# Layernorms on VectorE with the guard inside fused operations, transposes by tile in a bank of their own, and one unit of the first layer's maxima moved

## The chip, the core and the metric

The kernel runs on one core of a Trainium2 chip. The core has TensorE (matrix products, PE in the rows, with its weight loads listed apart as PEld), VectorE (DVE), ScalarE (ACT), GpSimd (POOL) and SyncE (SP, which issues the loads and stores). Each works through its own queue of instructions in order, and they are tied together by semaphores. TensorE writes into PSUM, which has eight banks of 128 x 512 fp32; the other engines read it from there. The metric is the device time of one execution in microseconds, and less is better. About 0.2% either way is what a measurement of this kernel can tell from no change.

## The reference

Two transformer blocks run one after the other on x (2 sequences of 512 rows, 128 features) with a context of 154 rows per sequence.

```python
# block L0: cross-attention, 16 heads of 8
probs = softmax((x @ Wq + bq) * SCALE @ (xf @ Wk + bk).T)      # by head
out = (probs @ (xf @ Wv + bv)) @ Wo + bo
h = (out - mean(out)) * rsqrt(var(out) + 1e-5) * ln_g + ln_b   # layernorm 0
x = x + out + gelu(h @ W1 + b1) @ W2 + b2
# block L1, 16 heads of 64
x = attn(ln(x, g1, b1), ln(x, g1, b1), ...) + x                # layernorm 1, self-attention
x = attn(ln(x, g2, b2), context, ...) + x                      # layernorm 2, cross-attention
x = geglu(ln(x, g3, b3), ...) + x                              # layernorm 3
```

## The kernel before

Rows of x lie in eight tiles of 128 rows, four for each sequence b. Work is written out by hand for each engine; the order of a queue is the order in which the code calls its functions, and there is no scheduler. Matrix products of the second block are done as three products of rounded parts (`three`); those of the first block run in fp32 or on rounded parts.

**First layer, attention.** The 16 heads of 8 features lie in four "steps" n of four heads for each sequence, each head in a row group of 32 partitions. A softmax here needs the largest score of each query first. So TensorE forms scores twice. `maxima0(n, k)` forms one **unit** of scores with queries as rows (four products of 24 rows, line 446), into a bank taken from the two ST banks in turn by `claim`, and VectorE reduces it to maxima (line 1803 for n up to 4, line 1808 behind). `turn0(n)` transposes the step's maxima (line 480), and VectorE subtracts them from the queries (`less_maxima0`, line 1818). `scores0(n, u)` then forms the scores with keys as rows (lines 511 and 514), ScalarE takes exponentials of them (line 1451 or 1453), and `weigh0(n, c)` multiplies them with the values in two parts (lines 534 and 540). The loop over n = 0 to 3 weaves step n's scores, step n - 1's weighing and step n + 1's maxima together in this order:

```python
weigh0(n - 1, 0); scores0(n, 0, 1); maxima0(n + 1, 1); weigh0(n - 1, 1)
scores0(n, 2); maxima0(n + 1, 2); scores0(n, 3); maxima0(n + 1, 3); scores0(n, 4)
maxima0(n + 2, 0); turn0(n + 1)        # then the next n; behind n = 3 comes to_queries0(0, 0)
```

`hold(count, dst)` (line 395) issues count fp32 products of zeros with 256 columns, two matmul instructions each, whose result nobody reads.

**Layernorm (n, b)**, n = 0 to 3 for the four of the reference and b for the sequence. VectorE takes statistics (`statistics`: lines 1838, 1841) and adds the guard 1e-5 to the variance (line 1844). ScalarE forms rsqrt as exp(-0.5 ln v) (`root`, lines 1496 and 1497, or `root_last`, 1686 and 1687). One step of Newton follows in four small operations (lines 1853 to 1856) and then one operation for each tile (line 1858) writes (x - mean) * rstd into XC, which shares its memory with xnT. One semaphore increment stands behind the last tile. `turn(n, b)` on TensorE waits for it and transposes four tiles (line 580), and ScalarE's `scale_features` reads them (lines 1508, 1511). (0, 0), (1, 0) and the two halves of (3, 1) run on VectorE as told; (0, 1), (1, 1), (2, 0), (2, 1) and (3, 0) have their Newton step and tile operations on GpSimd (`normal`).

**Where (0, 0) and (1, 0) stand.** Around (0, 0) TensorE does scores0(5, 0 and 1), a unit of maxima, hold(3), turn(0, 0), weigh0(5, 0), then hidden(0) (line 597, the product with W1) and second(0) (line 613). Around (1, 0) it does scores0(6, 1), hold(2), scores0(6, 2), maxima0(7, 2), weigh0(6, 0), turn(1, 0), weigh0(6, 1) and then `project_leading(0)` (line 735), with which the second layer starts. turn(1, 0) takes its bank from the two M banks in turn (`claim_m`), where maxima0(7, 2) stands just ahead of it. PV and DEN are two further banks; PV holds sequence 1's first weighing until ScalarE copies it out (`copy_half0(1, 0)`, semaphore `cp0_done`). turn(0, 0) writes DEN.

Of the kernel before, what the change touches and what calls it, by code (L numbers as in the profile page):

```python
# [8 lines left out]
B = 2  # L9
N = 512  # L10
NT = B * N // P
TB = N // P
# [9 lines left out]
EPS = 1e-5  # L22
# [9 lines left out]
ALU = mybir.AluOpType  # L32
# [3 lines left out]

COL = dict(bq0=0, bk0=4, nq0=8, nk0=9, ln_g=10, ln_b=11, b1=12, g1=16, c1=17, g2=18, c2=19, g3=20, c3=21, bp=22, low=30, bv0=31, tile=32, ones=36)
NCOL = 37

# [3 lines left out]
def build(nc, a, out):  # L43
    ctx = ExitStack()
    with ctx:
# [201 lines left out]

        apart = {("b0", 0), ("o", 0, 0), ("t", 0, 0)}

        def half_bank(key):  # L250


            if key in apart:
                return DEN[:, :]
            if key in three_ring:
                return wide[three_ring[key]][:, 0, :]
            return M[side[key]][:, :] if key in side else ST[ring[key]][:, 0, :]
# [65 lines left out]
        def exponentials_count(g, c, h=1):  # L323


            return 2 * (TB * g + c) + h + 1

        def queries_of(half):
# [6 lines left out]
        def _(pe):  # L335
# [207 lines left out]
            def to_queries0(b, s):  # L543

                pe.wait_ge(cp0_done, 2 * b + s + 1)
                if b == 0:
                    claim(("n0", b, s), mul0_done, 2 * b + s + 1)
                elif s == 1:
                    pe.wait_ge(mul0_done, 2 * b + s)
                u = queries0_bank(b, s)  # L550
                for qt in range(TB):
                    at = b * N + qt * P
                    ins = pe.transpose(u[:, qt * P:(qt + 1) * P], AT[:, 5 + s, at:at + P], ident[:, :])
                ins.then_inc(tn0_full, 1)
# [20 lines left out]
            def turn(n, b, among_maxima=True):  # L575

                pe.wait_ge(xc_done[n], b + 1)
                u = claim_half(("t", n, b), *((xn_done[n], b + 1) if n == 0 else (full_done1[n - 1], b + 1)), among_maxima)
                for t in range(TB):
                    ins = pe.transpose(u[:, t * P:(t + 1) * P], XC[:, TB * b + t, :], ident[:, :])  # L580
                ins.then_inc(t_done[n], 1)
# [59 lines left out]
            for n in range(TB):  # L641
                if n > 0:
                    weigh0(n - 1, 0)
                else:
                    hold(HOLD0, bank(("turn0", 0))[:, 1, :])
                scores0(n, 0, 1)
                maxima0(n + 1, 1)
                if n > 0:
                    weigh0(n - 1, 1)
                else:  # L650
                    pe.wait_ge(full_done, 6)
                    hold(HOLD0, PV)
                scores0(n, 2)
                maxima0(n + 1, 2)
                scores0(n, 3)
                maxima0(n + 1, 3)
                scores0(n, 4)
                if n < TB - 1:
                    maxima0(n + 2, 0)
                if n < TB - 1:  # L660
                    turn0(n + 1)
# [21 lines left out]
            maxima0(6, 0, 1)  # L683
            hold(3, DEN)
            turn(0, 0)
# [521 lines left out]
        def _(pool):  # L1207
# [108 lines left out]
            def add_bias(n, name, b, half=None):  # L1316

                if n == 1:
                    pool.wait_ge(xc_done[1], b + 1)
                first, count = rows_of(b, half)  # L1320
                for t in range(first, first + count):
                    ins = pool.tensor_tensor(X[:, t, :], X[:, t, :], rows[:, ROW[name], :], ALU.add)  # L1322
                ins.then_inc(bias_done[n], 1)
# [15 lines left out]
            for g in range(NPAIR):  # L1339
                if g == 2:  # L1340
                    normal(0, 1, O)
                    add_first(1)
                    pool.wait_ge(xc_done[0], B)
                    pool.wait_ge(resid_done, B)
# [56 lines left out]
        def _(act):  # L1401
# [91 lines left out]
            def root(n, b):  # L1493

                act.wait_ge(var_done[n], b + 1)
                link(act.activation(lnv[:, :, :], mv[:, :, 1:2], ACT.Ln))
                act.activation(rstd[:, :, :], lnv[:, :, :], ACT.Exp, scale=-0.5).then_inc(rs_done[n], 1)
# [183 lines left out]
            def root_last(half):  # L1681
# [3 lines left out]
                act.wait_ge(var_done[3], half + 2)  # L1685
                link(act.activation(lnv[:, s, :], mv[:, s, 1:2], ACT.Ln))
                act.activation(rstd[:, s, :], lnv[:, s, :], ACT.Exp, scale=-0.5).then_inc(rs_done[3], 1)
# [65 lines left out]
        def _(dve):  # L1753
# [79 lines left out]
            def statistics(n, src, b, part=None):  # L1833
# [6 lines left out]
                for t in range(count):  # L1840
                    ins = dve.bn_aggr(mv[:, s + t, :], st6[:, s + t, :])
                link(ins)
                v = mv[:, s:s + count, 1:2]
                dve.tensor_scalar(v, v, EPS, None, ALU.add).then_inc(var_done[n], 1)

            def layernorm(n, src, b, part=None):
# [5 lines left out]

                link(dve.tensor_tensor(k, r, r, ALU.mult))
                link(dve.tensor_tensor(k, k, v, ALU.mult))
                link(dve.tensor_scalar(k, k, -0.5, 1.5, ALU.mult, ALU.add))
                link(dve.tensor_tensor(r, r, k, ALU.mult))
                for t in range(count):
                    ins = dve.tensor_scalar(XC[:, first + t, :], src[:, first + t, :], mv[:, s + t, 0:1], rstd[:, s + t, 0:1],  # L1858
                                            ALU.subtract, ALU.mult)
                ins.then_inc(xc_done[n], 1)  # L1860

# [397 lines left out]
```

## Time and profile before

| | us |
|---|---|
| three runs, median (lowest to highest) | 436.43 (435.84 to 436.69) |
| the profiled execution, device time | 436.55 |
| its span, first to last instruction | 434.7 |
| TensorE busy in the span | 416.4 (96%) |
| VectorE / ScalarE / GpSimd busy | 269.5 / 246.9 / 228.4 |

The profile's chain of waits starts at the last instruction and goes back, at each step to whatever released it, so that a piece in it is time that ends the kernel later. The timeline gives instructions in order of time, with the idle time ahead of one in brackets and what released it. TensorE's matmuls are pipelined, so their busy share is no measure of how full the engine is.

### The profile page before, as it was taken

To read this page: it belongs to the slowest core of one execution; us is meant where nothing else is said; L and a number is where in the kernel's file an instruction comes from. 1 tells how busy PE (TensorE), PEld (TensorE's weight loads), DVE (VectorE), ACT (ScalarE), POOL (GpSimd) and SP (SyncE) were. 2 spreads that over 40 slices of the span, in tenths; PEclk is the share of its full clock that TensorE was granted. 3 is DMA by queue.
4 is the path that set the end of the run, shared out by engine and by line. 5 is a ranking of instruction groups with operands and counts; after the bars stand their busy time and mean duration, and the time that the engine had idled before them with its cause. 6 is when DMAs were issued, how large, how long until landed. Compare 5 with 4: busy or idle time off the path is not lost.

```text
span 434.7 us, 7112 instructions
## 1 busy us (share of the span) xinstructions
PE 416.4 (96%) x2652; PEld 278.1 (64%) x2652; DVE 269.5 (62%) x502; ACT 246.9 (57%) x547; POOL 228.4 (53%) x245
## 2 busy tenths in 40 slices
PE   8999999999999999999999999999889899999897
PEld 5644664576655766565666586555669667766597
DVE  2676836686884667557766745804965665566354
ACT  3855465565558465565565506647743777486333
POOL 5688101037884699346664547667332746566010
PEclk9999999999999999999999999999999999999999
DMA  7700000000000100000000100002001000000001
GB/s 240 248 2 2 2 2 0 2 0 2 0 2 1 38 2 0 2 0 2 0 2 0 50 8 32 2 0 75 0 2 48 2 0 2 2 1 2 0 2 48
DMA packets 8145, 8.89 MB, mean 20 GB/s; under 512 B 560, under 2 KB 6384, under 8 KB 8112
## 3 DMA queue, kind: packets, MB, share of 16 engines
q1 hardware_dynamic: 8112, 8.45, 6.2%
q8 instruction: 21, 0.34, 0.3%
q14 instruction: 12, 0.10, 0.1%
HBM read 7.92 MB, written 0.52 MB: 19 GB/s over the span
## 4 chain that ended last, share of the span: by engine, by line
PE 81%; DVE 11%; ACT 4%; issue 2%; POOL 1%; POOLq 0%
PE PV L813 13%; PE ST L782 11%; PE ST L401 6%; PE M L759 4%; PE ST L784 4%; PE ST L859 2%; ACT PT L1579 2%; PE ST L933 2%; PE ST L735 2%; DVE maxw L1983 2%; PE DEN L827 2%; PE ST L905 2%; PE ST L961 2%; PE ST L737 2%; PE M L846 2%
## 5 line engine op out<-in xcount | busy, mean ns | idle before, releaser
L1941 DVE TENSOR_REDUCE maxw<-M 128x1 f32<-128x512 f32 x128 | 83.8, 688 | 35.1 <-PE M L759 34.7
L1361 POOL TENSOR_TENSOR psums<-psums,PT 128x1024 f32<-128x1024 f32 x32 | 76.5, 2390 | 2.5
L1357 POOL TENSOR_TENSOR psums<-PT 128x1024 f32<-128x1024 f32 x16 | 38.2, 2388 | 74.0 <-ACT PT L1532 73.8
L782 PE MATMUL ST<-R 64*128 64x512 f32 x384 | 71.8, 400 | 0.5 <-DVE R L1977 0.5
L813 PE MATMUL PV<-PT,V 128*64 128x512 f32 x256 | 58.7, 599 | 0.0
L1380 POOL TENSOR_TENSOR PT<-PT,maxw 128x512 f32<-128x512 f32 x32 | 34.6, 1082 | 44.7 <-DVE maxw L1990 44.7
L782 PEld LDWEIGHTS ST<-R 64*128 64x128 f32 x384 | 46.5, 184 | 17.2 <-issue 11.5
L759 PE MATMUL M<-R 64*128 64x512 f32 x128 | 55.8, 447 | 0.0
L1579 ACT ACTIVATE PT<-ST,maxw 128x154 f32<-128x154 f32 x96 | 36.0, 394 | 19.8 <-DVE maxw L1983 19.6
L1532 ACT ACTIVATE PT<-ST 128x512 f32<-128x512 f32 x64 | 34.5, 595 | 9.6 <-PE ST L784 9.4
L813 PEld LDWEIGHTS PV<-PT,V 128*64 128x64 f32 x256 | 16.9, 136 | 35.3 <-issue 35.2
L1535 ACT ACTIVATE PT<-ST 128x1024 f32<-128x1024 f32 x32 | 32.8, 1026 | 10.4 <-PE ST L784 8.7
L784 PE MATMUL ST<-mrows,onesr 64*128 64x512 f32 x128 | 36.9, 391 | 0.0
L1322 POOL TENSOR_TENSOR X<-X,rows 128x128 f32<-128x128 f32 x24 | 10.4, 462 | 39.0 <-DVE xnT L1858 38.9
L1541 ACT ACTIVATE AT<-PV 128x512 f32<-128x512 f32 x16 | 9.6, 599 | 35.9 <-PE PV L813 35.9
L759 PEld LDWEIGHTS M<-R 64*128 64x128 f32 x128 | 22.9, 183 | 8.4 <-DVE maxw L1941 4.1
L905 PE MATMUL ST<-R,xh 128*128 128x308 f32 x96 | 23.2, 325 | 2.2 <-ACT PT L1579 1.2
L1983 DVE TENSOR_REDUCE maxw<-ST 128x4 f32<-128x616 f32 x24 | 18.8, 788 | 9.9 <-PE ST L905 9.8
L1522 ACT ACTIVATE R<-ST 128x1024 fp32r<-128x1024 f32 x16 | 16.4, 1026 | 13.4 <-PE ST L747 13.4
L1935 DVE TENSOR_TENSOR R<-ST,R 128x1024 fp32r<-128x1024 f32 x16 | 19.6, 1224 | 5.9 <-ACT R L1522 5.9
L784 PEld LDWEIGHTS ST<-mrows,onesr 64*128 64x128 f32 x128 | 21.3, 184 | 2.6 <-DVE mrows L1949 0.2
L1949 DVE TENSOR_TENSOR mrows<-M,cols 128x512 fp32r<-128x512 f32 x16 | 11.1, 691 | 17.5 <-PE M L771 17.3
(310 smaller groups left out, 889.9 us busy)
## 6 DMA issues: line engine op xcount, KB each, us to landing
Wo<-in_wo SPq DMA_DIRECT2D x2, 512.0 KB, 6.4
xnT<-in_xT SPq DMA_DIRECT2D x2, 256.0 KB, 3.2
psums<-in_sel SPq DMA_DIRECT2D x1, 512.0 KB, 6.4
X<-in_x SPq DMA_DIRECT2D x1, 512.0 KB, 7.7
w<-in_w SPq DMA_DIRECT2D x2, 256.0 KB, 7.9
PT<-in_wq SPq DMA_DIRECT2D x1, 512.0 KB, 8.5
PT<-in_wk SPq DMA_DIRECT2D x1, 512.0 KB, 8.6
PT<-in_wv SPq DMA_DIRECT2D x1, 512.0 KB, 7.8
```

The costliest lines, as they stand in the source:

```text
L759: pe.matmul(claim_m()[:, :], r[head(h), 0, c * P:(c + 1) * P], r[head(h), 1, :], start=True, stop=True).then_inc(m_full, 1)
L782: return pe.matmul(u[:, h, :], R[head(h), g % 3, part_k, 1, k], R[head(h), g % 3, part_q, 0, :], start=(n == 0), stop=False)
L784: return pe.matmul(u[:, h, :], onesr[head(h), :], mrows[head(h), g % 2, :], start=False, stop=True)
L813: ins = pe.matmul(PV[head(h), :], V[:, b * TB + c, (2 * j + h) * HD:(2 * j + h + 1) * HD], PT1[:, g % 2, c, h, :], start=(c == 0), stop=(c ...
L905: ins = pe.matmul(u[:, v, 0:2 * S], x[:, q], GX[c % 4][:, w, v, :], start=(n == 0), stop=(n == 2))
L1357: ins = pool.tensor_tensor(u, p[:, 0], p[:, 1], ALU.add)
L1361: ins = pool.tensor_tensor(u, u, p[:, c], ALU.add)
L1380: pool.tensor_tensor(p[:, :, 0:S1], p[:, :, 0:S1], inv.to_broadcast([P, 4, S1]), ALU.mult)
L1532: act.activation(PT1[:, g % 2, c, h], bank(("st", g, c))[:, h, :], ACT.Exp, scale=HD ** -0.5).then_inc(att.exp, 1)
L1535: act.activation(PT1[:, g % 2, c], bank(("st", g, c))[:, :, :], ACT.Exp, scale=HD ** -0.5).then_inc(att.exp, 2)
L1579: ins = act.activation(PX[:, c % 2, qt, k, 0:S], u[:, k // 2, (k % 2) * S:(k % 2 + 1) * S], ACT.Exp, bias=nmax[:, c % 2, qt, k:k + 1], acc ...
L1941: dve.tensor_reduce(maxw[:, g % 2, 0, at:at + 1], take()[:, :], AX, ALU.max, negate=True).then_inc(m_free, 1)
```

## The change

1. In the loop of the first layer, maxima0(n + 1, 2) goes ahead of weigh0(n - 1, 1), right behind maxima0(n + 1, 1).
2. In the layernorms that VectorE normalises, the operation that adds the guard to the variance is gone; ScalarE's Ln gets the guard as its bias (a new column of `cols`), and Newton's step is three scalar_tensor_tensor operations, one of which adds the guard again.
3. For n = 0 and 1 each tile of XC on VectorE has its own increment, and turn waits tile by tile. The waits of the other users count accordingly.
4. turn(1, 0) writes PV, and waits for cp0_done; to_queries0(1, 0), the next to write PV, waits until ScalarE has read the turned tiles.
5. hold(3) ahead of turn(0, 0) becomes hold(2).

```diff
-        apart = {("b0", 0), ("o", 0, 0), ("t", 0, 0)}
+        apart = {("b0", 0): DEN, ("o", 0, 0): DEN, ("t", 0, 0): DEN, ("t", 1, 0): PV}
...
+        def normal_count(n, b, t=TB - 1):
+            return b + 1 if n >= 2 else t + 1 if b == 0 else TB + 1
+        def by_vector(n, b):
+            return n == 3 and b == 1 or n < 2 and b == 0
...
             def turn(n, b, among_maxima=True):
-                pe.wait_ge(xc_done[n], b + 1)
+                pe.wait_ge(xc_done[n], normal_count(n, b, 0))
...
+                if (n, b) == (1, 0):
+                    pe.wait_ge(cp0_done, 3)
                 for t in range(TB):
+                    pe.wait_ge(xc_done[n], normal_count(n, b, t))
                     ins = pe.transpose(u[:, t * P:(t + 1) * P], XC[:, TB * b + t, :], ident[:, :])
...
-                maxima0(n + 1, 1)
+                maxima0(n + 1, 1, 2)
...
                 scores0(n, 2)
-                maxima0(n + 1, 2)
                 scores0(n, 3)
...
-            hold(3, DEN)
+            hold(2, DEN)
             turn(0, 0)
...
-                link(act.activation(lnv[:, :, :], mv[:, :, 1:2], ACT.Ln))
+                if by_vector(n, b):
+                    link(act.activation(lnv[:, :, :], mv[:, :, 1:2], ACT.Ln, bias=cols[:, COL["eps"]:COL["eps"] + 1]))
...
                     ins = dve.bn_aggr(mv[:, s + t, :], st6[:, s + t, :])
+                if by_vector(n, b):
+                    ins.then_inc(var_done[n], 1)
+                    return
...
-                link(dve.tensor_tensor(k, r, r, ALU.mult))
-                link(dve.tensor_tensor(k, k, v, ALU.mult))
-                link(dve.tensor_scalar(k, k, -0.5, 1.5, ALU.mult, ALU.add))
-                link(dve.tensor_tensor(r, r, k, ALU.mult))
+                link(dve.scalar_tensor_tensor(k, r, -0.5, r, ALU.mult, ALU.mult))
+                link(dve.scalar_tensor_tensor(k, v, EPS, k, ALU.add, ALU.mult))
+                link(dve.scalar_tensor_tensor(r, k, 1.5, r, ALU.add, ALU.mult))
...
-                ins.then_inc(xc_done[n], 1)
+                    if n < 2 or t == count - 1:
+                        ins.then_inc(xc_done[n], 1)
```

TensorE in the loop, n = 1, from scores0(1, 0 and 1) to scores0(1, 4), before; the products of 128x154 on ST are units of maxima, and PV is weigh0(0, 1):

```order
L511 MATMUL M<-R 128x512 [waits exp0_done,less0]
L511 MATMUL M<-R 128x512 [waits exp0_done]
L446 MATMUL ST1<-R 128x154 [waits m0_free,split0_done]
L446 MATMUL ST1<-R 128x154 x3
L540 MATMUL PV<-PT,psums 128x512 [waits exp0_done]
L511 MATMUL M<-R 128x512 [waits exp0_done]
L446 MATMUL ST0<-R 128x154 [waits less0,split0_done]
L446 MATMUL ST0<-R 128x154 x3
L511 MATMUL M<-R 128x512 [waits exp0_done]
L446 MATMUL ST1<-R 128x154 [waits m0_free,split0_done]
L446 MATMUL ST1<-R 128x154 x3
L514 MATMUL DEN<-R 128x512 [waits k0d_done,exp0_done]
```

The same stretch now, on the same engine:

```order
L520 MATMUL M<-R 128x512 [waits exp0_done,less0]
L520 MATMUL M<-R 128x512 [waits exp0_done]
L455 MATMUL ST1<-R 128x154 [waits m0_free,split0_done]
L455 MATMUL ST1<-R 128x154 x3
L455 MATMUL ST0<-R 128x154 [waits less0]
L455 MATMUL ST0<-R 128x154 x3
L549 MATMUL PV<-PT,psums 128x512 [waits exp0_done]
L520 MATMUL M<-R 128x512 [waits exp0_done] x2
L455 MATMUL ST1<-R 128x154 [waits m0_free,split0_done]
L455 MATMUL ST1<-R 128x154 x3
L523 MATMUL DEN<-R 128x512 [waits k0d_done,exp0_done]
```

The unit in the other ST bank has moved ahead of the weighing, and scores0(1, 2) and (1, 3) now follow each other directly.

VectorE in layernorm (0, 0), from the aggregated statistics (mv) to the tiles in xnT, before; R is less_maxima0(5), which stands between:

```order
L1803 TENSOR_REDUCE maxw<-ST0 128x2x2 [waits m0_full]
L1803 TENSOR_REDUCE maxw<-ST1 128x2x2 [waits m0_full]
L1803 TENSOR_REDUCE maxw<-ST0 128x2x2 [waits m0_full]
L1826 RECIPROCAL inv0<-ST1 128x32 [waits tn0_full]
L1829 TENSOR_TENSOR AT<-ST1,inv0 128x16x16 [waits inv0_done]
L1808 TENSOR_REDUCE maxw<-M 128x2 [waits m_full] x2
L1818 TENSOR_TENSOR R<-ST0,R 128x512 [waits t0_full]
L1826 RECIPROCAL inv0<-ST1 128x32 [waits tn0_full]
L1829 TENSOR_TENSOR AT<-ST1,inv0 128x16x16 [waits inv0_done]
L1808 TENSOR_REDUCE maxw<-M 128x2 [waits m_full] x6
```

And now:

```order
L1819 TENSOR_REDUCE maxw<-ST0 128x2x2 [waits m0_full]
L1819 TENSOR_REDUCE maxw<-ST1 128x2x2 [waits m0_full]
L1819 TENSOR_REDUCE maxw<-ST0 128x2x2 [waits m0_full]
L1842 RECIPROCAL inv0<-ST1 128x32 [waits tn0_full]
L1845 TENSOR_TENSOR AT<-ST1,inv0 128x16x16 [waits inv0_done]
L1824 TENSOR_REDUCE maxw<-M 128x2 [waits m_full] x2
L1834 TENSOR_TENSOR R<-ST0,R 128x512 [waits t0_full]
L1842 RECIPROCAL inv0<-ST1 128x32 [waits tn0_full]
```

The operation on mv is gone, and three operations stand between the root and the tiles in place of four.

TensorE around turn(1, 0) (ident, xnT), from scores0(6, 2) to `project`'s later half, before; PT, V and PT, psums are the two parts of weigh0(6):

```order
L514 MATMUL ST0<-R,recw 128x512 [waits k0d_done,exp0_done]
L446 MATMUL M<-R 128x154 [waits m_free,split1_done]
L446 MATMUL M<-R 128x154 x3
L534 MATMUL DEN<-PT,V 32x512 [waits w2_read,cp0_done,exp0_done]
L534 MATMUL DEN<-PT,V 32x512 x3
L580 MATMUL M<-ident,xnT 128x128 [waits m_free,xc_done1]
L580 MATMUL M<-ident,xnT 128x128 x3
L540 MATMUL DEN<-PT,psums 128x512 [waits exp0_done]
L735 MATMUL ST1<-xh,Wq 128x512 [waits xn_done1,exp0_done,split_k1,split_q1]
L735 MATMUL ST1<-xh,Wq 128x512
L737 MATMUL ST1<-xh,Wk 128x512 x2
L446 MATMUL M<-R 128x154 [waits xfull0_done,m_free,split1_done]
L446 MATMUL M<-R 128x154 x3
```

And now:

```order
L523 MATMUL ST0<-R,recw 128x512 [waits k0d_done,exp0_done]
L455 MATMUL M<-R 128x154 [waits m_free,split1_done]
L455 MATMUL M<-R 128x154 x3
L543 MATMUL DEN<-PT,V 32x512 [waits w2_read,cp0_done,exp0_done]
L543 MATMUL DEN<-PT,V 32x512 x3
L594 MATMUL PV<-ident,xnT 128x128 [waits xc_done1,cp0_done]
L594 MATMUL PV<-ident,xnT 128x128 [waits xc_done1] x3
L549 MATMUL DEN<-PT,psums 128x512 [waits exp0_done]
L748 MATMUL ST1<-xh,Wq 128x512 [waits xn_done1,exp0_done,split_k1,split_q1]
L748 MATMUL ST1<-xh,Wq 128x512
L750 MATMUL ST1<-xh,Wk 128x512 x2
L455 MATMUL M<-R 128x154 [waits m_free,split1_done]
L455 MATMUL M<-R 128x154 x3
```

The transposes write PV; their wait for the maxima's bank (m_free) is gone, a wait for cp0_done has come in, and each has its own wait on the tiles.

## Rows read from the trace of the kernel before

**Rows 1.** The page's chain that ended last: shares of the span by engine.

```profile
PE 81%; DVE 11%; ACT 4%; issue 2%; POOL 1%; POOLq 0%
```

**Rows 2.** Chain in order of time, loop step n = 1: start us, us, what.

```profile
28.10 1.52 DVE maxw L1803 x2
...
29.75 0.63 PE ST L480 x4
30.38 0.99 PE PV L534 x8
```

**Rows 3.** Timeline of steps 1 and 3: start, us, engine, line, operation, [idle before].

```profile
26.03 0.45 PE L446 MATMUL ST<-R 24*128 24x154 f32 x4
...
26.45 1.12 PE L540 MATMUL PV<-PT,psums 128*128 128x512 f32 x2
...
26.65 0.80 DVE L1803 TENSOR_REDUCE maxw<-ST 128x4 f32<-128x616 f32 x1 [0.83 <-PE ST L446]
...
27.70 0.49 PE L511 MATMUL M<-R 28*128 28x512 f32 x1
...
27.85 0.53 PE L446 MATMUL ST<-R 24*128 24x154 f32 x4
...
28.10 2.23 DVE L1803 TENSOR_REDUCE maxw<-ST 128x4 f32<-128x616 f32 x3 [0.65 <-PE ST L446]
...
28.30 0.50 PE L514 MATMUL DEN<-R 128*128 128x512 f32 x1
...
38.61 1.08 ACT L1451 ACTIVATE PT<-M 128x512 f32<-128x512 f32 x2 [0.40 <-PE M L511]
...
40.17 0.16 PEld L534 LDWEIGHTS DEN<-PT,V 128*32 128x32 f32 x8 [0.17 <-issue]
```

**Rows 4.** Timeline of layernorm (0, 0) and turn(0, 0).

```profile
51.12 0.17 DVE L1844 TENSOR_SCALAR mv<-mv 128x4 f32<-128x4 f32 x1
51.20 0.68 DVE L1818 TENSOR_TENSOR R<-M,R 128x512 fp32r<-128x512 f32 x1
...
51.80 0.16 DVE L1853 TENSOR_TENSOR lnv<-rstd 128x4 f32<-128x4 f32 x1
...
52.48 1.94 ACT L1453 ACTIVATE PT<-ST 128x1024 f32<-128x1024 f32 x2 [0.71 <-PE ST L511]
...
52.55 1.56 PE L395 MATMUL DEN<-work 128*128 128x256 f32 x6
52.60 1.11 DVE L1858 TENSOR_SCALAR xnT<-psums,mv,rstd 128x128 f32<-128x128 f32 x4
...
54.48 0.16 PEld L534 LDWEIGHTS PV<-PT,V 128*32 128x32 f32 x8 [0.17 <-ACT PT L1453]
```

**Rows 5.** VectorE's groups by form: out<-in xcount | busy, mean ns of one | idle.

```profile
L1964 DVE SCALAR_TENSOR_TENSOR recw<-recw,cols,work 128x512 fp32r<-128x512 f32 x2 | 1.5, 750 | 0.1
```

**Rows 6.** Timeline of layernorm (1, 0), turn(1, 0) and the start of the second layer.

```profile
67.53 0.17 DVE L1844 TENSOR_SCALAR mv<-mv 128x4 f32<-128x4 f32 x1
...
69.15 0.16 PEld L534 LDWEIGHTS DEN<-PT,V 128*32 128x32 f32 x8 [0.23 <-ACT PT L1453]
69.17 1.12 DVE L1858 TENSOR_SCALAR xnT<-X,mv,rstd 128x128 f32<-128x128 f32 x4
...
70.83 0.63 PE L580 MATMUL M<-ident,xnT 128*128 128x128 f32 x4 [0.61 <-DVE maxw L1808]
...
72.53 0.70 PE L735 MATMUL ST<-xh,Wq 128*128 128x512 f32 x2 [0.21 <-ACT xh L1508]
```

**Rows 7.** Timeline of the last layernorm, (3, 1), second half.

```profile
411.24 7.38 PE L961 MATMUL ST<-Wo,AT 128*128 128x128 f32 x64 [1.02 <-DVE AT L2139]
...
418.75 3.74 PE L991 MATMUL PV<-V,AT 128*128 128x128 f32 x32
...
421.39 0.60 DVE L1858 TENSOR_SCALAR xnT<-X,mv,rstd 128x128 f32<-128x128 f32 x2
```

**Rows 8.** Busy time by stretch: engine us (count), PEclk the granted clock, DMA share, GB/s.

```profile
55.00:73.00 18.00, 17.03 (x100) 9.86 (x93) 8.65 (x30) 11.06 (x16) 1.70 (x4) 1.00 0.00 1
```

More of the change, by code:

```diff
@@ L34 @@
 AX = mybir.AxisListType.X
-COL = dict(bq0=0, bk0=4, nq0=8, nk0=9, ln_g=10, ln_b=11, b1=12, g1=16, c1=17, g2=18, c2=19, g3=20, c3=21, bp=22, low=30, bv0=31, tile=32, ones=36)
-NCOL = 37
+COL = dict(bq0=0, bk0=4, nq0=8, nk0=9, ln_g=10, ln_b=11, b1=12, g1=16, c1=17, g2=18, c2=19, g3=20, c3=21, bp=22, low=30, bv0=31, tile=32, ones=36, eps=37)
+NCOL = 38
 ROW = dict(bo0=0, b20=1, bo1=2, bo2=3, bf=4)
@@ L246, in bank @@
             return wide[three_ring[key]] if key in three_ring else ST[ring[key]]
-        apart = {("b0", 0), ("o", 0, 0), ("t", 0, 0)}
+        apart = {("b0", 0): DEN, ("o", 0, 0): DEN, ("t", 0, 0): DEN, ("t", 1, 0): PV}
         def half_bank(key):
             if key in apart:
-                return DEN[:, :]
+                return apart[key][:, :]
             if key in three_ring:
@@ L547, in to_queries0 @@
                     claim(("n0", b, s), mul0_done, 2 * b + s + 1)
+                elif s == 0:
+                    pe.wait_ge(full_done1[0], 1)
                 elif s == 1:
@@ L1318, in add_bias @@
                 if n == 1:
-                    pool.wait_ge(xc_done[1], b + 1)
+                    pool.wait_ge(xc_done[1], normal_count(1, b))
                 first, count = rows_of(b, half)
@@ L1342, in _ @@
                     add_first(1)
-                    pool.wait_ge(xc_done[0], B)
+                    pool.wait_ge(xc_done[0], normal_count(0, 1))
                     pool.wait_ge(resid_done, B)
@@ L1495, in root @@
                 act.wait_ge(var_done[n], b + 1)
-                link(act.activation(lnv[:, :, :], mv[:, :, 1:2], ACT.Ln))
+                if by_vector(n, b):
+                    link(act.activation(lnv[:, :, :], mv[:, :, 1:2], ACT.Ln, bias=cols[:, COL["eps"]:COL["eps"] + 1]))
+                else:
+                    link(act.activation(lnv[:, :, :], mv[:, :, 1:2], ACT.Ln))
                 act.activation(rstd[:, :, :], lnv[:, :, :], ACT.Exp, scale=-0.5).then_inc(rs_done[n], 1)
@@ L1685, in root_last @@
                 act.wait_ge(var_done[3], half + 2)
-                link(act.activation(lnv[:, s, :], mv[:, s, 1:2], ACT.Ln))
+                link(act.activation(lnv[:, s, :], mv[:, s, 1:2], ACT.Ln, bias=cols[:, COL["eps"]:COL["eps"] + 1]))
                 act.activation(rstd[:, s, :], lnv[:, s, :], ACT.Exp, scale=-0.5).then_inc(rs_done[3], 1)
@@ L2232 @@
     cols[::16, COL["ones"]] = 1
+    cols[:, COL["eps"]] = EPS
     rows = np.stack([get(n) for n in ("L0_xattn_bo", "L0_xattn_b2", "L1_xattn_bo1", "L1_xattn_bo2", "L1_xattn_bf")])
```

## The prediction

> **What bounds the kernel now.** I read the chain of waits first. TensorE has 81% of it and VectorE 11% [rows 1], so an edit on VectorE is worth something only where TensorE's queue stands still for it, and the question at each edit is who ends the wait there. The reader should look at three places and at the end. In the first layer's loop the chain leaves TensorE once in each step: two reductions of maxima, 28.10 to 29.62, and only then turn0 at 29.75, followed by weigh0 at 30.38 [rows 2]. The timeline shows why: VectorE is done with the step's first reduction at 27.45 and sits idle for 0.65 us until the next unit of scores arrives, and then has three in a row [rows 3]. At layernorm (0, 0) the statistics, the root, Newton's step and the tiles follow each other, with TensorE filling its wait by hold [rows 4]. At layernorm (1, 0) the transposes wait 0.61 us, and not for the tiles but for a reduction of maxima [rows 6]. In the last layernorm TensorE is never the one that waits [rows 7].
>
> **The change part by part.** The sum is made against the profiled execution, 436.55 us with a span of 434.7; it lies 0.12 above the median of the runs shown, 436.43.
>
> *The moved unit.* It adds nothing, but moves four loads and four products ahead of the second half of the weighing, so that and the two scores behind it start later by some d. A pair of scores and a unit in the other row groups took 0.42 us until the next product over all rows (26.03 to 26.45), and a score with a unit that follows in its own row group took 0.60 (27.70 to 28.30) [rows 3]. With the second unit added, the first stretch becomes like the second, so d is about 0.18 us. That is nearly free: scores0(1, 3) already stood until 27.70, since it waited for the exponential that frees its bank, and scores0(1, 2), with d, starts then too. So the third unit is still complete at 27.85 + 0.53 = 28.38. What changes is VectorE: the reduction of the moved unit falls into its idle 0.65 us, and the last one that turn0 needs starts 0.17 behind 28.38, the lag from 26.48 to 26.65, at 28.55 and not at 28.86. It takes 0.76 (half of the chain's 1.52), ends at 29.31 and not at 29.62, and turn0 follows 0.31 us earlier. The bounds: if the moved unit costs what a unit takes alone, 0.45 [rows 3], the gain is 0.31 - 0.27 = 0.04; if the idle 0.65 goes altogether, 0.65. I take 0.31, as it uses the lags of the same step. Steps 0, 1 and 2 have this form: 0.93. In step 3 no turn0 follows but to_queries0(0, 0), and then weigh0(3, 0) at 40.17, which also needs two exponentials that end at 38.61 + 1.08 = 39.69. They start later by d, so they end at 39.87, and weigh0 can follow 0.06 later, the lag from 54.42 to 54.48 at the next place [rows 4]: 40.17 - 39.93 = 0.24. What is late next in this step is ScalarE. Together 1.17 us.
>
> *Layernorm (0, 0).* Taking out the guard's operation saves 0.17 us and a gap of 0.03 ahead of both the root and less_maxima0(5), which stands behind it on VectorE. Newton's four operations step by (52.60 - 51.80) / 4 = 0.20 us; three make 0.60 and not 0.80. The new operation is not in the trace at this size. The nearest rows are a two-tensor operation of 0.16 on four columns and of 0.68 on 512 [rows 4], and a scalar_tensor_tensor of 0.75 on 512 [rows 5]: so it takes between 0.16 and 0.16 + 0.07 = 0.23 us, and I take the lower. The tiles would end 0.40 earlier, and with one hold less (1.56 for three, so 0.5 each) turn(0, 0) would be 0.2 + 0.5 = 0.7 earlier. That is not what arrives. weigh0(5, 0), next in TensorE's queue, started at 54.48 behind ScalarE's exponentials, which end at 52.48 + 1.94 = 54.42 [rows 4]; they come forward only by the 0.20 of less_maxima0, and scale_features stands behind them on ScalarE. So the place gives 0.20; Newton's step, the waits by tile and the hold give nothing here, as the exponentials cover them. Bounds: 0 if the root or the exponentials do not come forward, 0.7 if something I have not seen lets weigh0 go with the transposes.
>
> *Layernorm (1, 0).* The guard goes (0.20, since two reductions behind it on VectorE move up by as much), and one operation of Newton's (0.20): the tiles start at 68.80 in place of 69.17 and the last ends at 69.92. weigh0(6, 0) started at 69.15 after 0.23 us of waiting for an exponential that stands behind the root on ScalarE [rows 6]; it comes forward by the root's 0.20 to 68.95 and takes about 1.0, like the one at 30.38 [rows 2]. The transposes then start at about 69.95, with three tiles long done and the fourth just done. Before they started at 70.83, held by the M bank: its reduction stands behind the tiles on VectorE. That makes 0.88 us, and it arrives: project_leading at 72.53 had waited for ScalarE's scaling of exactly these tiles [rows 6]. PV must have been copied by then; that copy stands on ScalarE ahead of the exponential for weigh0(6, 1), and weigh0(6, 0) covers it. Bounds: 0.37 if the new bank and the waits by tile bring nothing, 0.88 + 0.23 = 1.11 if the exponential's wait goes too.
>
> *Layernorm (3, 1).* Its two halves shorten by 0.4 each and bring nothing. TensorE is in out_last from 411.24 to 418.62 and in last_product from 418.75 to 422.49, while the second half's tiles are done at 421.99 [rows 7]. The waits added to the other turns are for counts reached already, and the maxima's units in rows 3 carry such waits with no gap; nothing.
>
> The sum: 1.17 + 0.20 + 0.88 = 2.25 us, so a span of 432.45 and a time of 434.30 for an execution like the profiled one, or 434.2 against the median. After the third place TensorE is the bound until the end and every later wait hangs on it, so I expect no loss on the way.
>
> **The rivals.** *The moved unit is held by the array.* scores0(n, 0 and 1) and the moved unit use the same two row groups. If its loads had to wait for them to end, d would be 0.45 rather than 0.18, and a step would bring 0.04 (the bound above), step 3 nothing: 0.12 + 0.20 + 0.88 = 1.20, a time of 435.3. Against it: at 27.85 products of such a unit run while a score of 0.49 that began at 27.70 is in flight [rows 3]. This is a rule of the Trainium skill (TensorE: Matmul & The Clock Gate, The mechanism): weight loads overlap matmuls in flight only where the row group differs. Taken strictly it would give this rival's 435.3, the rows give 434.2, and the trace bears it out only in part. Chance 0.15.
>
> *TensorE's clock falls.* One hold less and up to 0.5 us of standing behind turn(0, 0) (0.7 less the 0.20 that arrive) leave TensorE emptier just there, and the granted clock drops from 2.4 to 1.2 GHz. This would be the slower case. In the stretch from 55 to 73 us TensorE is busy for 17.03 us at a granted clock of 1.00 [rows 8]; at the lower level the same work adds up to that much again. If half of the stretch is lost it adds 8.5 us, so 434.3 + 8.5 = 442.8; from 2.25 us on it eats the whole gain. Against it: the stretch has an idle place of 0.61 us ahead of 70.83 [rows 6], at 1.00 before and after it, and the change takes that one away. The Trainium skill (TensorE: Matmul & The Clock Gate, Why this matters for your kernels) has the rule behind it: an idle TensorE goes back to half rate. Chance 0.04.
>
> *The gain does not reach the end.* Something later could keep its own time, a load or GpSimd's sums. The DMA share in the middle is 0.00 [rows 8], and all later work hangs on TensorE, so this is unlikely: 436.4, chance 0.06.
>
> **How the numbers follow.** The forecast has 0.75, the held unit 0.15, the gain that gets lost 0.06, the clock 0.04. The likeliest is 434.2. The upper end of the range takes in the held unit (435.3), with layernorm (1, 0) at a lower value than mine: 435.3 + 0.4 = 435.7. The lower end: 0.45 in each of three steps, 0.24, 0.5 at (0, 0) and 1.11 make 3.2, so 433.2 against the median. The lost gain and the clock stay out. Faster by over 0.2% means under 435.56: nearly all of the forecast and some two thirds of the held unit, 0.85. Within 0.2%: 0.10. Slower: 0.05. The 0.2% is about what a measurement of this kernel can tell from no change.
>
> **What would show it.** In the profile after, VectorE's reductions in the loop stand in two pairs with little idle between, and turn0(2) starts about 0.6 us earlier than 29.75 (two steps). weigh0(5, 0) still waits for ScalarE, and turn(0, 0) is done before it. turn(1, 0) starts as weigh0(6, 0) ends, 2.2 us earlier than 70.83, and TensorE does not wait for maxima there. From then on every row stands 2.2 us earlier, to the last. I am wrong if turn0 moves by under 0.1 us for each step of the loop, if turn(1, 0) waits for cp0_done, or if the shift behind turn(1, 0) is no longer there in the last rows.

## The result, and the profile after

| | before | after |
|---|---|---|
| median of four runs each (lowest to highest), us | 436.27 (435.84 to 436.69) | 434.05 (433.38 to 434.63) |
| the profiled execution, device time, us | 436.55 | 434.26 |
| its span, us | 434.7 | 432.4 |
| TensorE's granted clock in it | 1.00 | 1.00 |

The ratio is 0.9947, with a 95% interval from 0.9935 to 0.996: faster by 2.2 us. The forecast was 434.2.

All of the change but the last layernorm's arithmetic sits between 19 and 71 us of the span, and TensorE's first turn0 is the last row ahead of it. That row stands at 19.12 before and at 19.41 after: this execution was 0.29 us late already in its start-up, which the change doesn't touch. So the rows are counted from the first turn0 on. In the table each place is the start of TensorE's first instruction there, except aggr (VectorE's first aggregated statistics of layernorm (0, 0)) and second_out (VectorE's first operation on the output of second(0), the start of layernorm (1, 0)).

| us from turn0(0) | turn0(1) | turn0(2) | turn0(3) | weigh0(3, 0) | aggr | turn(0, 0) | weigh0(5, 0) | hidden(0) | second_out | turn(1, 0) | project_leading(0) | out_last |
|---|---|---|---|---|---|---|---|---|---|---|---|---|
| before | 5.35 | 10.63 | 15.91 | 21.05 | 31.59 | 34.83 | 35.36 | 36.36 | 46.37 | 51.71 | 53.41 | 392.12 |
| after | 4.92 | 9.82 | 14.72 | 19.63 | 30.09 | 32.68 | 33.63 | 34.62 | 44.63 | 49.17 | 50.90 | 389.61 |
| gained by then | 0.43 | 0.81 | 1.19 | 1.42 | 1.50 | 2.15 | 1.73 | 1.74 | 1.74 | 2.54 | 2.51 | 2.51 |

At turn(0, 0) 2.15 us are gained and 0.42 of it is gone again one instruction later, at weigh0(5, 0). From project_leading on, the 2.51 stay to out_last, and 0.07 come to them in the last layernorm, behind that row. With 0.29 lost at the start 2.29 are left, and the span shows 2.3.

The page's chain by engine, after (it answers to [rows 1]):

```profile
PE 82%; DVE 9%; ACT 5%; issue 2%; POOL 1%; DMA 1%; SPq 0%; POOLq 0%
```

VectorE has 9% of the chain where it had 11%. The same chain in order of time, loop step n = 1 (it answers to [rows 2]):

```profile
28.28 0.81 DVE maxw L1819
29.23 0.63 PE ST L489 x4
29.86 1.00 PE PV L543 x8
```

One reduction is left between TensorE's third unit and turn0, where there were two. The timeline of that step (it answers to [rows 3]):

```profile
25.89 0.68 PE L455 MATMUL ST<-R 24*128 24x154 f32 x8
26.50 1.13 PE L549 MATMUL PV<-PT,psums 128*128 128x512 f32 x2
26.51 1.51 DVE L1819 TENSOR_REDUCE maxw<-ST 128x4 f32<-128x616 f32 x2 [0.82 <-PE ST L455]
27.55 0.50 PE L520 MATMUL M<-R 28*128 28x512 f32 x2
27.89 0.35 PE L455 MATMUL ST<-R 24*128 24x154 f32 x4
28.28 1.60 DVE L1819 TENSOR_REDUCE maxw<-ST 128x4 f32<-128x616 f32 x2 [0.27 <-PE ST L455]
29.23 0.63 PE L489 MATMUL ST<-ident,maxw 128*128 128x128 f32 x4 [0.19 <-DVE maxw L1819]
```

VectorE's four reductions stand in two pairs (the fourth is the first unit of the step after next), with 0.27 us of idle between them in place of 0.65. The eight products of two units together take 0.61 us until the weighing (25.89 to 26.50), where the four took 0.42.

Layernorm (0, 0), after (it answers to [rows 4]):

```profile
49.91 0.30 ACT L1510 ACTIVATE lnv<-mv,cols 128x4 f32<-128x4 f32 x1 [3.29 <-DVE mv L1857]
50.48 0.16 DVE L1872 SCALAR_TENSOR_TENSOR lnv<-rstd 128x4 f32<-128x4 f32 x1
51.05 1.94 ACT L1466 ACTIVATE PT<-ST 128x1024 f32<-128x1024 f32 x2 [0.60 <-PE ST L520]
51.07 1.11 DVE L1876 TENSOR_SCALAR xnT<-psums,mv,rstd 128x128 f32<-128x128 f32 x4
51.12 1.13 PE L404 MATMUL DEN<-work 128*128 128x256 f32 x4
52.09 0.60 PE L594 MATMUL DEN<-ident,xnT 128*128 128x128 f32 x4
53.04 1.06 PE L543 MATMUL PV<-PT,V 128*32 128x512 f32 x8 [0.35 <-ACT PT L1466]
```

The transposes (line 594) start at 52.09 and are done at 52.69, and then TensorE stands for 0.35 us until ScalarE's exponentials end at 51.05 + 1.94 = 52.99. The new operation on four columns takes 0.16 us. The lines of VectorE's order given with the change are of the loop and do not reach this layernorm. The timeline has it: behind the statistics nothing is left on mv, three operations start at 50.48, 50.68 and 50.87, and the tiles at 51.07.

Layernorm (1, 0) and the start of the second layer, after (it answers to [rows 6]):

```profile
66.09 0.30 ACT L1510 ACTIVATE lnv<-mv,cols 128x4 f32<-128x4 f32 x1 [0.58 <-DVE mv L1857]
66.53 1.01 ACT L1466 ACTIVATE PT<-ST 128x1024 f32<-128x1024 f32 x1
67.30 1.12 DVE L1876 TENSOR_SCALAR xnT<-X,mv,rstd 128x128 f32<-128x128 f32 x4
67.58 1.07 PE L543 MATMUL DEN<-PT,V 128*32 128x512 f32 x8
68.58 0.66 PE L594 MATMUL PV<-ident,xnT 128*128 128x128 f32 x4
70.31 0.70 PE L748 MATMUL ST<-xh,Wq 128*128 128x512 f32 x2 [0.21 <-ACT xh L1524]
```

The transposes follow the weighing with no idle time; the last tile is done at 67.30 + 1.12 = 68.42, ahead of them. In the last layernorm (it answers to [rows 7]) TensorE is in out_last from 409.02 to 416.40, as the chain has it, its transposes of the first half's tiles follow at once, and the second half's tiles come behind that, at 418.85, as before:

```profile
409.02 7.38 PE ST L974 x64
416.40 0.22 PE ST L984 x2
```

```profile
418.85 0.60 DVE L1876 TENSOR_SCALAR xnT<-X,mv,rstd 128x128 f32<-128x128 f32 x2
```

The same stretch of 18 us as in [rows 8], by the same view, after:

```profile
55.00:73.00 18.00, 17.73 (x102) 10.71 (x100) 9.81 (x30) 9.93 (x15) 1.69 (x4) 1.00 0.00 1
```

TensorE is busy for 17.73 us of it where it was for 17.03, at the same granted clock.

### The profile page after: what moved, and what is told of

It is laid out like the page before. It is cut to its first block, busy times and chain, and to the rows that moved or that the text cites. A ratio compares the mean times of both kernels' runs of the same rounds, so it can differ in the third digit from the quotient of the medians.

```text
span 432.4 us, 7098 instructions
## 1 busy us (share of the span) xinstructions
PE 415.7 (96%) x2650; PEld 277.3 (64%) x2650; DVE 268.8 (62%) x494; ACT 246.8 (57%) x547; POOL 227.9 (53%) x245
## 4 chain that ended last, share of the span: by engine, by line
PE 82%; DVE 9%; ACT 5%; issue 2%; POOL 1%; DMA 1%; SPq 0%; POOLq 0%
PE PV L826 13%; PE ST L795 11%; PE ST L410 7%; PE M L772 4%; PE ST L797 4%; PE ST L872 2%; ACT PT L1595 2%; PE ST L946 2%; PE ST L748 2%; DVE maxw L2002 2%; PE DEN L840 2%; PE ST L918 2%; PE ST L974 2%; PE ST L750 2%; PE M L859 2%
```

## The experiments

The medians of one kernel in different batches differ by some tenths (the changed kernel once more, e12, has 433.67). Parts of this change are worth 0.1 to 1.4 us, so each run is read by its trace too, counted from turn0(0) as above.

**The unit alone, and all but the unit.** The kernel before with the unit moved (e1), and the changed kernel with the unit where it was (e2).

```diff
 # e1, from the kernel before (e2: the reverse, from the changed kernel)
-                maxima0(n + 1, 1)
+                maxima0(n + 1, 1, 2)
...
-                maxima0(n + 1, 2)
```

> The kernel before with the moved unit alone. If the parts add up as the two traces suggest, turn0(1), turn0(2) and turn0(3) come 0.44, 0.82 and 1.20 us earlier against the first scores of the loop, weigh0(3, 0) 1.43, and everything behind keeps that: about 434.9 us, against 436.3 for before. If the moved unit is held by the array (its row groups are those of the scores in flight), a step gains 0.04 and the time is 436.2. If the gain of the changed kernel is that of the layernorms, the loop's steps keep their length and the time is 436.3.

> The changed kernel with the unit back behind the weighing; all else as changed. If the parts add up, it loses the loop's 1.43 us and keeps 0.24 at layernorm (0, 0) and 0.80 at (1, 0): about 435.4 us against 434.05 for the changed kernel. If the layernorms need the earlier loop (or gain more without it), it stands at 436.2 or at 434.4.

| us from turn0(0) | weigh0(3, 0) | second_out | project_leading(0) | time, median | ratio (95%) |
|---|---|---|---|---|---|
| e1 | 19.64 | 44.87 | 51.91 | 434.95 | 0.9969 (0.9958 to 0.9981) |
| e2 | 21.05 | 46.05 | 52.31 | 435.45 | 0.9979 (0.997 to 0.9988) |

e1 stands at weigh0(3, 0) where the changed kernel does (19.64 and 19.63), e2 where the kernel before does (21.05 both). By project_leading the unit is worth 53.41 - 51.91 = 1.50 and the rest 53.41 - 52.31 = 1.10; together 2.60 against the 2.51 of both. The two add up and neither hides the other. That the unit is held by the array, at 0.12 for the loop, is out.

**The bank, and the arithmetic.** The changed kernel with turn(1, 0) in the M banks again (e3), and with the guard's own operation and Newton's four steps again but the bank and the waits by tile kept (e5).

```diff
 # e3
-... ("t", 0, 0): DEN, ("t", 1, 0): PV}
+... ("t", 0, 0): DEN}
...
-                if (n, b) == (1, 0):
-                    pe.wait_ge(cp0_done, 3)
 # e5
             def by_vector(n, b):
-                return n == 3 and b == 1 or n < 2 and b == 0
+                return False
...
-                link(dve.scalar_tensor_tensor(k, r, -0.5, r, ALU.mult, ALU.mult))
-                link(dve.scalar_tensor_tensor(k, v, EPS, k, ALU.add, ALU.mult))
-                link(dve.scalar_tensor_tensor(r, k, 1.5, r, ALU.add, ALU.mult))
+                link(dve.tensor_tensor(k, r, r, ALU.mult))
+                link(dve.tensor_tensor(k, k, v, ALU.mult))
+                link(dve.tensor_scalar(k, k, -0.5, 1.5, ALU.mult, ALU.add))
+                link(dve.tensor_tensor(r, r, k, ALU.mult))
```

> The changed kernel with turn(1, 0) in an M bank again, waits by tile and fused operations kept. If the bank is what held the transposes, they stand again behind a reduction of maxima that VectorE does behind the tiles, and start about 0.4 us later than with PV (half of the 0.80 at this place): 434.45 us. If the tiles themselves are the limit, the transposes start as before the edit: 434.05. If the bank is all of the 0.80: 434.85.

> The changed kernel with the old layernorm arithmetic on VectorE: guard as an operation of its own, Ln without bias, Newton in four; bank, waits by tile, unit and hold as changed. If the bank and the waits by tile carry layernorm (1, 0), the tiles there end 0.4 us later and only the last transpose feels it, and what is lost is the guard's 0.1 to 0.2 us ahead of the exponentials at each of the two places: about 434.3. If the fused operations carry the gain there, 0.4 us at (1, 0) and 0.2 at (0, 0) are lost: 434.65. In the last layernorm both expect nothing.

| us | aggr to hidden(0) | second_out to project_leading(0) | time, median | ratio (95%) |
|---|---|---|---|---|
| before | 4.77 | 7.04 | 436.27 | |
| after | 4.53 | 6.27 | 434.05 | 0.9947 (0.9935 to 0.996) |
| e3 | 4.53 | 6.56 | 434.46 | 0.996 (0.9948 to 0.9973) |
| e5 | 4.76 | 6.38 | 433.95 | 0.9946 (0.9933 to 0.9959) |

At (0, 0) the arithmetic is the whole gain: with the old operations it is 4.76, though the waits by tile and the shorter hold are in place. At (1, 0) the loss without the bank is 0.29 and without the arithmetic 0.11, of 0.77; the waits by tile were not tried alone, so how the other 0.37 is shared is open. The medians of e5 and of the changed kernel can't be told apart, although the trace has e5 later by 50.90 to 51.29 = 0.39 us at project_leading; 0.39 is 0.09% of the time.

The timeline of e3 shows what held its transposes:

```profile
68.51 0.86 DVE L1820 TENSOR_REDUCE maxw<-M 128x2 f32<-128x308 f32 x2
69.08 0.63 PE L590 MATMUL M<-ident,xnT 128*128 128x128 f32 x4 [0.26 <-issue]
```

The row names no releaser, but by the code the transposes wait for a reduction to read the M bank out. The first of the two behind the tiles ends at about 68.51 + 0.43 = 68.94, and the transposes start 0.14 behind it, the lag that turn0 has behind its reduction in the chain before (29.62 to 29.75). So it is taken to be that reduction, as in [rows 6], but with less in front of it: 0.26 us of idle and not 0.61.

The timeline of e5 shows why the arithmetic matters so little there:

```profile
67.02 1.07 PE L543 MATMUL DEN<-PT,V 128*32 128x512 f32 x8
67.05 1.11 DVE L1877 TENSOR_SCALAR xnT<-X,mv,rstd 128x128 f32<-128x128 f32 x4
68.02 0.66 PE L594 MATMUL PV<-ident,xnT 128*128 128x128 f32 x4
```

The transposes start at 68.02, when three of the four tiles are done and the fourth (until 68.16) is not, and no idle time stands in front of them: the weighing sets the start, not the tiles.

**The holds.** Three holds (edit 5 undone, e4), none ahead of turn(0, 0) (e11), and none at the three places around both layernorms (e6).

```diff
 # e4: hold(3, DEN); e11: without the line
-            hold(2, DEN)
             turn(0, 0)
 # e6: also without hold(2) ahead of scores0(5, 0, 1) and ahead of scores0(6, 2)
```

> The changed kernel with hold(3) ahead of turn(0, 0) again. In the changed kernel the transposes end 0.35 us before weigh0(5, 0) may start. If the exponentials cover the hold, the third one fills this place and at most 0.15 us are lost: 434.0 to 434.2. If the hold stood on the path, 0.5 us are lost: 434.55.

> The changed kernel without the three holds near layernorms (0, 0) and (1, 0): none ahead of scores0(5, 0), turn(0, 0) and scores0(6, 2), so TensorE is idle there for up to 1.1 us more at each. If TensorE's clock was never near falling at these places, all work next in the queue still waits for the same exponentials, the granted clock of 49 to 73 us stays 1.00, fp32 products of 512 columns keep their 0.6 to 0.7 us and the time is 434.0, within 0.2. If the holds are what keeps the clock, which is the rival in which one hold less costs time, products behind the gaps take up to twice as long and the time is 436 to 443.

> The changed kernel without any hold ahead of turn(0, 0); the other holds stay. Without all three holds the granted clock fell to 0.79 between 49 and 55 us in the profiled execution and hidden(0) began slowly. If the hold ahead of scores0(5, 0) is the one that keeps the clock, this kernel stays at 1.00 and at 434.05. If it is the one ahead of the transposes, which the change shortened, the granted clock falls again in part of the executions, hidden(0)'s first four products take over 3 us in place of 2, and these executions are 1.3 to 1.7 us longer.

| us from turn0(0) | turn(0, 0) | weigh0(5, 0) | hidden(0) | second_out | time, median | ratio (95%) |
|---|---|---|---|---|---|---|
| after: hold(2) | 32.68 | 33.63 | 34.62 | 44.63 | 434.05 | 0.9947 (0.9935 to 0.996) |
| e4: hold(3) | 33.11 | 33.64 | 34.64 | 44.64 | 433.52 | 0.9943 (0.9931 to 0.9955) |
| e11: none there | 32.16 | 33.64 | 35.50 | 46.21 | 434.70 | 0.996 (0.9945 to 0.9976) |
| e6: none at all | 32.15 | 33.67 | 35.04 | 46.32 | 434.24 | 0.9961 (0.9946 to 0.9975) |

With three the transposes come 0.43 later and weigh0(5, 0) where it was: edit 5 brings nothing. Without the hold they come 0.52 earlier, again weigh0(5, 0) does not move, and then 1.58 us are lost by second_out (e11). Windows tell why (of the last three columns the first is the granted clock). Of the changed kernel:

```profile
49.00:55.00 6.00, 5.35 (x32) 2.88 (x31) 3.79 (x17) 4.39 (x6) 0.96 (x1) 1.00 0.00 0
55.00:65.00 10.00, 9.94 (x60) 6.58 (x58) 4.21 (x10) 5.15 (x7) 0.00 (x0) 1.00 0.01 2
```

The same windows of e11:

```profile
49.00:55.00 6.00, 4.86 (x23) 1.76 (x23) 3.04 (x12) 4.39 (x6) 0.18 (x1) 0.76 0.00 0
55.00:65.00 10.00, 9.94 (x59) 6.62 (x57) 3.46 (x8) 4.63 (x6) 0.00 (x0) 0.97 0.01 2
```

In e11 the granted clock is 0.76 in the first stretch, a mean of times at 2.4 and at 1.2 GHz, and 0.97 in the second. By tenths of a microsecond it is 1.00 up to 52.1 and 0.50 from 52.2 to 55.5:

```profile
51.00:52.00 1.00, 0.79 (x4) 0.36 (x3) 1.00 (x4) 1.00 (x2) 0.00 (x0) 1.00 0.00 0
53.00:54.00 1.00, 1.00 (x8) 0.00 (x0) 0.00 (x0) 1.00 (x1) 0.00 (x0) 0.50 0.00 0
```

Its timeline there:

```profile
50.29 1.12 DVE L1875 TENSOR_SCALAR xnT<-psums,mv,rstd 128x128 f32<-128x128 f32 x4
50.78 1.01 PE L594 MATMUL DEN<-ident,xnT 128*128 128x128 f32 x4 [0.37 <-DVE xnT L1875]
52.26 1.93 PE L543 MATMUL PV<-PT,V 128*32 128x512 f32 x8 [0.47 <-ACT PT L1465]
54.12 2.69 PE L611 MATMUL ST<-xnT,w 128*128 128x512 f32 x4
```

The weighing takes 1.93 us and not 1.06, and the first four products of hidden(0) 2.69 and not 1.98. The transposes take 1.01 and not 0.60 for another reason: the clock on record is still 1.00 there, and without the hold they start before VectorE is done with the tiles (50.29 + 1.12 = 51.41) and wait for them one by one. The Trainium skill (TensorE: Matmul & The Clock Gate, Why this matters for your kernels) puts such a fall down to idle gaps between bursts of matmuls of a length that does not occur here. None in these rows is over 0.47 us, and the clock fell all the same; the measurement decides. Ahead of the fall stand idle places of 0.37 and 0.47 us with the drawn-out transposes between them; which of this brings it was not tried. It doesn't fall each time. Of e6's twelve executions six had a mean clock of 1.00 and took 433.3 to 433.8 us, and six 0.996 or less and took 434.7 to 437.0; of e11's six it was three and three. With two or three holds ahead of turn(0, 0) it was at least 0.999 in every execution of every kernel here. By the medians of these halves the fall costs 435.0 - 433.5 = 1.5 us in e6 and 435.15 - 434.24 = 0.9 in e11, by the trace 1.58. In these runs the hold prevents it and costs nothing. Neither case of e6's expectation came out whole: the clock does fall, but only one of its twelve executions reaches 436 us. Of e11's, the case with the fall came out in kind; hidden(0)'s first products take 2.69 us where over 3 were expected, and by the medians the loss is under the 1.3 us it gave as the least.

**Two orders that might be better.** Since weigh0(5, 0) waits for exponentials behind turn(0, 0), ScalarE could scale the turned tiles between the two exponentials, and hidden(0) go ahead of weigh0(5, 0) (e7). And since 0.27 us of VectorE's idle are left in the loop, the third unit could go ahead of scores0(n, 2) (e8; e10 for n = 0 and 1 only; e9 is e7 with e8).

```diff
 # e8 (e10: TB - 2 for TB - 1)
+                if n < TB - 1:
+                    maxima0(n + 1, 3)
                 scores0(n, 2)
                 scores0(n, 3)
-                maxima0(n + 1, 3)
+                if n == TB - 1:
+                    maxima0(n + 1, 3)
 # e7, ScalarE; on TensorE weigh0(5, 0) moves into hidden(0), behind maxima0(6, 2, 3)
-            exponentials0(5, 0, 1)
+            exponentials0(5, 0)
             scale_features(0, 0)
+            exponentials0(5, 1)
```

> The changed kernel with ScalarE's scale_features(0, 0) between the two exponentials of step 5 instead of behind them, and TensorE's weigh0(5, 0) behind the first half of hidden(0). In the changed kernel the transposes are done 0.35 us before weigh0(5, 0) may start, since it waits for the second exponential. If ScalarE's order is what covers the shorter layernorm here, hidden(0) starts right behind the scaling and the idle 0.35 us goes: 0.3 to 0.5 us less, about 433.65. If the order of the gelu's table and of the later exponentials takes it back, 434.05.

> The changed kernel with maxima0(n + 1, 3) ahead of scores0(n, 2) and scores0(n, 3) in the steps n = 0 to 2 of the loop. VectorE's last two reductions still start 0.27 us late, on this unit. If the chain of each step still runs through them, turn0(1) to turn0(3) come 0.2 us earlier for each step, 0.6 in all: 433.45 us. If the exponentials, which then come 0.2 us later, are the next bound at weigh0(n, 0), nothing is gained: 434.05, or 0.2 lost.

> Both moves of the two kernels ahead in one: if both hold, they lie at different places and add up to about 1.0 us: 433.0. If TensorE's queue is the bound behind, one of them is swallowed and it stands at the better of the two.

> The kernel in which the third unit goes ahead of the two scores, but only in the steps n = 0 and 1. With it in step 2 as well, weigh0(2, 0) waited 0.36 us for the exponential of scores0(2, 4), whose bank it writes, and all but 0.15 of the 0.60 us gained was lost there. If that wait is the whole loss, turn0(3) comes 0.4 us earlier than in the changed kernel, counted from turn0(0), and project_leading keeps the 0.4: about 433.65 us. If ScalarE takes it back at weigh0(3, 0) in any case, 0.15 stays: 433.9.

> The changed kernel once more, unaltered, beside the others on the same chip. Its executions differ by when TensorE's first products become fast: in the profiled executions so far turn0(0) lies anywhere from 18.2 to 19.6 us, and what is behind keeps that. If that is all the spread, the median is 434.05 within 0.3, and counted from turn0(0) every row stands as in the first profile, project_leading 50.9 us behind it. If one hold less lets the clock fall in some executions, some stand at 435.4 or above.

| us from turn0(0) | turn0(1) | turn0(2) | turn0(3) | weigh0(3, 0) | hidden(0) | second_out | time, median | ratio (95%) |
|---|---|---|---|---|---|---|---|---|
| e12 (changed) | 4.91 | 9.81 | 14.71 | 19.63 | 34.70 | 44.70 | 433.67 | 0.9944 (0.9932 to 0.9955) |
| e7 | 4.91 | 9.81 | 14.71 | 19.62 | 34.19 | 45.15 | 434.02 | 0.996 (0.9946 to 0.9974) |
| e8 | 4.69 | 9.41 | 14.12 | 19.47 | 34.47 | 44.47 | 433.54 | 0.9942 (0.993 to 0.9954) |
| e9 | 4.70 | 9.42 | 14.13 | 19.48 | 34.04 | 45.01 | 434.11 | 0.9953 (0.9941 to 0.9965) |
| e10 | 4.71 | 9.42 | 14.35 | 19.26 | 34.26 | 44.26 | 433.41 | 0.9935 (0.9923 to 0.9947) |

e7 brings hidden(0) forward by 0.43 against the changed kernel (34.62) and gives second_out 0.52 later (44.63): the weighing's microsecond now stands between the two halves of hidden(0), where in the changed kernel it filled the time in which ScalarE scales the tiles. That time is a new wait ahead of hidden(0) now, 0.92 us:

```profile
51.79 0.78 ACT L1524 ACTIVATE xnT<-DEN,cols 128x512 f32<-128x512 f32 x1 [0.65 <-PE DEN L594]
52.67 1.95 PE L611 MATMUL ST<-xnT,w 128*128 128x512 f32 x4 [0.92 <-issue]
54.93 1.06 PE L543 MATMUL PV<-PT,V 128*32 128x512 f32 x8
```

e8 is 0.60 ahead at turn0(3) (14.12 and 14.72) and only 0.16 at weigh0(3, 0). The timeline shows where most of the rest went:

```profile
33.47 0.60 ACT L1467 ACTIVATE PT<-DEN 128x512 f32<-128x512 f32 x1
34.22 1.06 PE L543 MATMUL DEN<-PT,V 128*32 128x512 f32 x8 [0.36 <-ACT PT L1467]
```

weigh0(2, 0) writes the bank DEN, and so waits for the exponential of scores0(2, 4), which reads DEN: a new wait of 0.36. In e9 both show, and by the trace they add up as a loss and a gain: second_out is 0.14 earlier than in e7 (45.01 and 45.15), about e8's 0.16, and the 1.0 us expected is not there. e10 leaves step 2 as it was and is 0.37 ahead at weigh0(3, 0) and at second_out. It has the lowest median, 433.41, and beats the kernel before (436.19 in its batch); against the changed kernel only the trace tells it (0.20 to 0.37 us, 389.41 at out_last against 389.61).

## Why the prediction was right, and where its terms were off

**The moved unit** was forecast at 1.17 and measured 1.42. The step that missed is the 0.31 for each turn0: 0.43, 0.38 and 0.38 (step 3: 0.23 of 0.24). d was as taken: 0.61 - 0.42 = 0.19. The mis-sized term is the lag of 0.17 from a unit's products to its reduction. The third unit ends by the profile at 27.89 + 0.35 = 28.24 and its reduction starts at 28.28, 0.04 behind; the reduction then takes 0.81 and not 0.76. That is 0.13 - 0.05 = 0.08 for a step, and 0.31 + 0.08 = 0.39. The lag is one between a modelled end of matmuls and a wait, 0.17 at the one place and 0.04 at the other: it is no constant. Why step 0 has 0.05 more than the others was not tried.

**Layernorm (0, 0)** was forecast at 0.20 and gave 0.24, with the cover as told: weigh0(5, 0) waits 0.35 us for ScalarE (e5 shows that the arithmetic brings it all, and e4 that the hold brings nothing). e5 undoes the guard and Newton's step together; that it is the guard follows from the order of VectorE's queue, in which less_maxima0(5), for which the scores ahead of these exponentials wait, stands ahead of Newton's step. Another 0.08 was gained between weigh0(3, 0) and aggr (10.54 to 10.46), the scatter between traces of one kernel (10.53 in e12, which is the changed kernel).

**Layernorm (1, 0)** was forecast at 0.88 and gave 7.04 - 6.27 = 0.77. The step that missed is "it comes forward by the root's 0.20" for weigh0(6, 0). ScalarE's Ln takes 0.30 us with the guard's column as its bias, and took 0.20 without, as this row of the kernel before has it (timeline, ScalarE):

```profile
67.74 0.20 ACT L1496 ACTIVATE lnv<-mv 128x4 f32<-128x4 f32 x1 [0.79 <-DVE mv L1844]
```

I costed the guard's way into Ln at nothing. Counted from second_out, Ln starts 0.20 earlier, the exponential for weigh0(6, 0) only 0.11 (from 68.09 - 65.49 = 2.60 to 66.53 - 64.04 = 2.49) and weigh0(6, 0) 0.12 (3.66 to 3.54). That is 0.08 of the missing 0.11; the other 0.03 are lost between the transposes and project_leading (1.70 to 1.73). The rest went as told: the transposes follow that weighing at once, with the tiles done. The forecast's start of the tiles, 68.80, takes 0.37 off where its two terms make 0.40; they came 0.42 earlier, counted from second_out, and as the weighing ends behind them this changed nothing.

**The way to the end** loses nothing: 2.51 at project_leading and at out_last. The gain that gets lost on the way is out.

**Layernorm (3, 1)** was put at nothing and gave 0.07. The forecast looked at the second half's tiles; the first half's, done at 417.81 + 0.60 = 418.41 before, are turned right behind out_last, and this piece of the chain is shorter now (0.22, above). Before it was:

```profile
418.62 0.29 PE ST L971 x2
```

It is 0.29 in the three traces with the old arithmetic (before, e1, e5) and 0.22 in the eleven with the new.

**The clock** did not fall, but my reasons were wrong. I argued that an idle place of 0.61 us at 1.00 before and after it speaks against a fall, and priced half of a stretch of 17 us at 8.5. e11 shows a fall with gaps of at most 0.47, and a price of 1.58: the length of a gap alone doesn't decide it here. e7 says the same from the other side: with hold(2) in place TensorE stood for 0.92 us and the clock stayed at 1.00. Edit 5 takes one of three holds for no gain in time, as e4 shows, and no run shows a loss by it either. How little of a hold would still do was not measured.

The sum: 1.42 + 0.24 + 0.77 = 2.43, 0.08 ahead of aggr and 0.07 in (3, 1), 2.58 in place of the 2.25 forecast. The terms forecast were 0.25 too low in the loop and 0.11 too high in (1, 0); these offset each other in part. That the profiled execution took 434.26 us where 434.30 was forecast is luck: its start-up took 0.29 away again.

## What to carry to other kernels

Where one engine waits for the last of several pieces of another, fill the idle time of the waiting chain by moving a piece ahead of work that is needed later, and look at each step for which bank or exponential then becomes the next to wait for: the same move paid in two steps and was given back in the third. An operation that is folded into another as an operand need not be free: Ln's bias cost 0.10 us, while the three scalar_tensor_tensor take 0.16 each like the operations they replace. Price it by a row that has that operand. A hold that fills a wait on someone else's work costs nothing, and should be shortened only for a gain that the place behind it really gets.

## What was unexpected of the hardware

**The start-up scatters.** In the chain of the first 10 us eight products follow the same hold. In e5:

```profile
1.33 3.78 PE DEN L404 x8
5.11 3.52 PE ST L422 x8
```

And in e3:

```profile
5.11 4.75 PE ST L422 x8
```

They take 3.52 us in the one and 4.75 in the other, with a granted clock of 1.00 on record for 0 to 10 us in both. turn0(0) stands between 18.22 and 19.68 over all profiles. The changed kernel has two profiled executions, this one and e12; they differ by 0.84 us at turn0(0) and by 0.75 in time. So the start-up may be most of the 1.2 us between executions of one kernel, though the others have no trace to show it, and a part worth 0.1 to 0.4 us is seen in the trace and not in a median. What sets it is open.

**Ln with a bias** from a column of SBUF takes 0.30 us on 128 x 4, and 0.20 without.

**The clock falls in some executions and not in others.** One and the same kernel, without the hold ahead of turn(0, 0), had a mean clock of 0.996 in three executions of six, with no gap over 0.47 us in the rows of one of them. With hold(2) in place a gap of 0.92 us (e7) went by at 1.00.
